# Loading ten small tables as runs of eight rows per partition instead of single rows

### What does this kernel compute?

```python
e = jnp.stack([tbl_0[ids[:, 0]], ..., tbl_25[ids[:, 25]]], axis=1)      # 2048 x 26 x 128, float32
all_emb = jnp.concatenate([bottom[:, None, :], e], axis=1)
gram = jnp.einsum('bfd,bgd->bfg', all_emb, all_emb)
z = gram[:, triu_i, triu_j]                                              # 351 pairs
h = jnp.concatenate([z, bottom], axis=1)
h = jnp.maximum(h @ W_top1 + b_top1, 0.0)                                # 479 -> 512
h = jnp.maximum(h @ W_top2 + b_top2, 0.0)                                # 512 -> 256
y = h @ W_top3
```

### What does the change do?

A table's source is viewed so that partition p holds the rows 8p to 8p+7, which lie together in memory, where it held the rows p, p+125, p+250 and so on. The load is issued as two DMAs, of 112 and of 13 partitions, and ScalarE waits for both. The constants that the ids are compared with follow the new order of the rows. `V` is 1000, `VP` 125, `VC` 8.

```diff
+RAW_PARTS = slice(0, 112), slice(112, VP)
...
             def load_raw(n):
                 wait(sp, part_lo, n - 1)
-                sp.dma_start(raw[:, n % 2, :, :], tables[PICKED[n]].rearrange("(c p) d -> p c d", p=VP))\
-                    .then_inc(raw_in[n % 2], 16)
+                rows_of = tables[PICKED[n]].rearrange("(p c) d -> p c d", p=VP)
+                for part in RAW_PARTS:
+                    sp.dma_start(raw[part, n % 2, :, :], rows_of[part, :, :]).then_inc(raw_in[n % 2], 16)
...
             def cut_high(n):
-                act.wait_ge(raw_in[n % 2], 16 * (n // 2 + 1))
+                act.wait_ge(raw_in[n % 2], 16 * len(RAW_PARTS) * (n // 2 + 1))
...
-    consts[:, P:] = np.arange(P)[:, None] + VP * np.arange(VC)[None, :]
+    consts[:, P:] = VC * np.arange(P)[:, None] + np.arange(VC)[None, :]
```

### Where does the old version spend its time?

How to read it: one execution, slowest core, us unless ns; L and a number is a source line. 1 busy time by engine, 2 the same in 40 slices (tenths; PEclk the granted TensorE clock), 3 DMA queues, 4 the chain that set the end, 5 groups by cost and what they waited for, 6 DMA issues and landing times.

```text
span 576.5 us, 14514 instructions
## 1 busy us (share of the span) xinstructions
PE 412.2 (71%) x6074; PEld 355.2 (62%) x6074; DVE 222.0 (39%) x437; ACT 156.3 (27%) x266; POOL 364.9 (63%) x532
## 2 busy tenths in 40 slices
PE   0476654959779595979859595866949579495887
PEld 0466642948558583858649483756728567295775
DVE  4546370614517161442716252233704227063110
ACT  0223430213403131213403232213312125032332
POOL 7986068861878458681868648783587817878001
PEclk9965775879869597787959697695967879697989
DMA  5544711720126101530117101441015301142110
GB/s 166 140 134 135 236 31 46 236 51 8 46 81 203 28 23 46 198 86 14 37 41 233 47 19 47 149 142 24 21 51 194 95 14 34 47 139 61 50 57 16
DMA packets 41207, 49.41 MB, mean 86 GB/s; under 512 B 20932, under 2 KB 33409, under 8 KB 40150
## 3 DMA queue, kind: packets, MB, share of 16 engines
q1 hardware_dynamic: 32644, 31.68, 17.6%
q0 software_dynamic: 8512, 17.25, 11.1%
q10 hardware_dynamic: 18, 0.01, 0.0%
HBM read 38.42 MB, written 10.49 MB: 85 GB/s over the span
## 4 chain that ended last, share of the span: by engine, by line
PE 54%; issue 20%; DMA 10%; DVE 8%; another core or an unknown queue 4%; ACT 3%; SPq 1%; DVEq 0%; ACTq 0%
PE turn_ps L360 19%; PE gram_ps L375 14%; DMA work<-tbl 9%; DVE onehot L568 7%; PE mlp_ps L403 7%; PE turn_ps L346 5%; PE mlp_ps L414 5%; PE mlp_ps L389 3%; DVE parts L586 1%; ACT feat L465 1%; ACT parts L528 1%; PE mlp_ps L420 1%; SPq L228 1%; DMA scratch_last<-gram 0%
## 5 line engine op out<-in xcount | busy, mean ns | idle before, releaser
L316 POOL DMA_INDIRECT rows<-tbl,idx x262 | 263.6, 1006 | 169.7 <-PE gram_ps L375 104.0
L360 PE MATMUL turn_ps<-onehot,parts 125*128 125x256 f32 x1232 | 195.6, 320 | 71.2 <-issue 34.1
L360 PEld LDWEIGHTS turn_ps<-onehot,parts 125*128 125x128 f32 x1232 | 180.8, 226 | 81.4 <-issue 53.6
L568 DVE TENSOR_SCALAR onehot<-ids,const 125x512 fp32r<-125x512 f16 (+1 forms) x384 | 169.0, 512 | 106.4 <-remote 45.2
L375 PE MATMUL gram_ps<-feat 128*27 128x27 f32 x4096 | 83.8, 207 | 71.4 <-issue 66.9
L375 PEld LDWEIGHTS gram_ps<-feat 128*27 128x27 f32 x4096 | 62.8, 117 | 98.1 <-issue 95.6
L465 ACT ACTIVATE feat<-turn_ps 128x512 f32<-128x512 f32 (+2 forms) x80 | 78.5, 1025 | 132.7 <-PE turn_ps L346 111.7
L579 DVE COPY gram<-gram_ps 128x432 f32<-128x432 f32 x32 | 29.4, 920 | 201.7 <-PE gram_ps L375 148.6
L320 POOL MEMSET spacer<- 128x256 f32 x262 | 99.2, 379 | 0.1
L476 ACT ACTIVATE feat<-turn_ps 128x256 f32<-128x256 f32 (+1 forms) x96 | 45.6, 584 | 174.9 <-PE turn_ps L360 86.7
L346 PE MATMUL turn_ps<-const,rows 128*128 128x128 f32 x278 | 49.7, 306 | 17.7 <-DMA rows<-tbl,idx 12.7
(11 more groups left out here) (17 smaller groups left out, 57.6 us busy)
## 6 DMA issues: line engine op xcount, KB each, us to landing
ids<-idx_cols SPq DMA_DIRECT2D x7, 1280.0 KB
scratch<-gram SPq DMA_DIRECT2D x7, 864.0 KB
work<-tbl SPq DMA_DIRECT2D x10, 500.0 KB
rows<-tbl,idx POOLq DMA_INDIRECT x262
scratch<-gram SPq DMA_DIRECT2D x7, 416.0 KB
pairs<-scratch SPq DMA_DIRECT2D x84, 29.2 KB
rows<-bottom SPq DMA_DIRECT2D x16, 64.0 KB, 1.9
ids<-idx_cols SPq DMA_DIRECT2D x1, 1024.0 KB
```

The lines of the kernel that those rows point to most:

```text
L316: pool.indirect_dma_start(rows[t][:, j, :], None, tables[TABLE_AT[j - 1]], bass.IndirectOffsetOnAxis(ap=idx[t][:, j - 1:j], axis=0)).then_ ...
L360: last = pe.matmul(turn_ps[:, n % RING, 2 * a:2 * a + 2, :], parts[:, x, m, c, :], onehot[g % HOT][:, c, a * NB:(a + 1) * NB], start=(c == ...
L568: last = dve.tensor_scalar(onehot[g % HOT][:, c, 0:len(group) * NB], ids16[0:VP, (group.start - X0) * NB:(group.stop - X0) * NB], const[0: ...
```

### What were the times without the change?

| what | value |
|---|---|
| time, median of 3 runs | 574.19 us (573.09 to 580.17) |
| profiled execution: its own time / span in the trace | 578.37 us / 576.5 us |
| granted TensorE clock, mean | 0.802 |
| PE busy | 412.2 us (71%) |
| VectorE busy | 222.0 us (39%) |
| ScalarE busy | 156.3 us (27%) |
| GpSimd busy | 364.9 us (63%) |
| raw loads in the chain that ended last (`DMA work<-tbl`) | 9% of the span |

### What happened to the run time?

New time over old: 0.9688, so faster.

| | before | after |
|---|---|---|
| time, median of the runs | 579.33 us (573.09 to 585.4, 10 runs) | 561.1 us (555.7 to 564.68, 10 runs) |
| ratio, 95% interval | | 0.9688 (0.9639 to 0.9738) |
| profiled execution: own time / span | 578.37 / 576.5 us | 564.58 / 562.8 us |

The change made the kernel about 3.1% faster. The two profiled executions differ by 13.7 us of span.

What follows compares the result with a forecast made beforehand. The head was bound by a load, cut and subtraction loop of 10.6 us per two tables, afterwards by engines at about 7.5; five pairs 15.5 plus first table 2, less 2 to 3: 574 - 15 = 559 us, range 550 to 568.

Steps and rivals of the forecast that it cites:

- After the change the engines set the pace: In the head: with faster raw loads, TensorE and VectorE bound a pair of tables, about 7.5 us against 10.6.
- The pair of tables: Head, per two tables: TensorE's products 2 x 3.75 us, VectorE's comparisons 4.30 and subtractions 2.5; about 7.5 us.
- five pairs 15.5 us, the first table 2 us: Head's saving: five pairs of tables give 15.5 us, the earlier first table perhaps 2 us.
- A load: One raw table's load after the change, estimated at 4.5 us from a 256 KB ids load that took 4.7.
- 2 to 3 us by the gathers' pace and a lower granted clock: Give-back in the head: GpSimd's gathers at about 1.5 us each and a lower clock take 2 to 3 us.
- the prediction's way to a slower kernel: First block: raw packets stretch each of 34 gathers by 1 us or more, end at about 585 us; slower 0.05.

### Why was the prediction right?

559 us was forecast (550 to 568) and 561.1 measured: faster by 3.1%. The forecast took 15 us off 574.19, the median of three runs; over ten runs the kernel before took 579.33, and the change took 18.2 off that. So it is partly luck that 559 came within 2 us: the saving was forecast 3 us too small, from a start 5 us too low.

**The main cause** of the gain is that the load of a raw table (1,000 rows, 500 KB, cut by ScalarE and VectorE before TensorE can use it) went at the pace of a few DMA engines, about five by its rate. Cut into loads of 112 and 13 partitions it runs on more of them, and a table takes 3.83 us in place of 5.34. Three kernels show it. With the loads cut into 112 and 13 partitions but the old single rows of 512 bytes, the time was 561.34 us, ratio 0.976 (0.9704 to 0.982). With the runs of 4 KB but one load of 125 partitions it was 572.38 us, ratio 0.997 (0.9915 to 1.002). With the cut at 124 and 1, also in 4 KB runs, it was 585.12 us, ratio 1.018 (1.0124 to 1.0238). From the starts of ScalarE's cuts of the second and the tenth table, eight tables apart:

| kernel | partitions of the two loads | fullest engine, KB (partitions per engine x 4 KB) | us a table |
|---|---|---|---|
| before | 125 | 25 x 4 = 100, if five engines | (63.17 - 20.44) / 8 = 5.34 |
| long runs alone | 125 | 100, if five | (61.10 - 18.52) / 8 = 5.32 |
| 124 and 1 | 124, 1 | 31 x 4 to 32 x 4 = 124 to 128, if four | (74.55 - 22.21) / 8 = 6.54 |
| split in two, but single rows of 512 bytes | 112, 13 | 7 x 4 + 4 = 32, if sixteen and thirteen | (46.45 - 14.59) / 8 = 3.98 |
| the change | 112, 13 | 7 x 4 + 4 = 32, if sixteen and thirteen | (45.28 - 14.61) / 8 = 3.83 |
| the change, loads after the second left out | | | (44.55 - 16.45) / 8 = 3.51 |

In the first three rows the fullest engine moves 19.2 to 20.0 GB/s, the rate that the queue of these loads has an engine over the whole run (31.68 MB in 17.6% of sixteen engines' 576.5 us, 19.5 GB/s). There the time goes with the load of the fullest engine, not with the length of the runs or the number of DMAs. With 112 and 13 the loads no longer set the pace, so 3.83 us only bounds them: 500 KB in that time is 134 GB/s, at least seven engines at 19.5. No run shows the engines one by one; five and four are worked out from the rates, and sixteen and thirteen are not shown.

The Trainium skill (DMA: Bandwidth & Descriptors, on why a DMA increments its semaphore by 16) has a DMA take the largest count up to 16 that divides its outer dimension: 5 for 125, 4 for 124, 16 for 112, 13 for 13. The paces of the loads of 125 and of 124 partitions agree with it; that of 112 and 13 does not speak against it, and no run here shows the 16. The Trainium skill (same page, its specifications) wants 512 bytes or more in a transfer for the full rate; with 23,894 packets in place of 32,644 the queue's share of the engines' time stayed at 17.6%, which agrees too.

**"After the change the engines set the pace"** was right. With the loads after the second table left out altogether, the last table's products started only 1.2 us earlier (47.46 against 48.62 us), although ScalarE's wait for loads halved from 26.9 to 13.4 us; a table then took 3.51 us, so the loads still cost 0.3 us of 3.83. The pair of tables was put at 7.5 us and took 7.7, in part by luck. The 7.5 was TensorE's, two sets of products at 3.75 us; after the change the ten sets took 24.1 us in all, 4.8 a pair. The busiest engine was VectorE, 27.2 of 32.0 us between 13 and 45 us (TensorE 22.0), and the prediction had it at 6.8 us a pair.

**The sum** was "five pairs 15.5 us, the first table 2 us". From the first cut to the last the stretch shrank from 47.8 to 32.5 us, by 15.3; the first cut came 2.6 us earlier (15.35 to 12.76). Both terms hold. A load was put at 4.5 us; two in the chain of waits of the kernel after took 5.25 and 3.76.

**The step that was mis-sized and half wrong** is what is given back, "2 to 3 us by the gathers' pace and a lower granted clock". The clock did the reverse: it was granted, on average, at 0.75 of full speed between 15 and 63 us before, and at 0.95 between 13 and 45 us after. In these rows, before and then after, the columns are the stretch, its length, busy time of PE, PEld, DVE, ACT and POOL (instructions), granted clock, DMA share and GB/s:

```profile
15.00:63.00 48.00, 31.01 (x156) 28.57 (x156) 28.78 (x50) 16.47 (x20) 35.30 (x50) 0.75 0.50 141
```

```profile
13.00:45.00 32.00, 22.01 (x145) 21.05 (x145) 27.22 (x44) 15.83 (x20) 29.05 (x37) 0.95 0.62 182
```

The gathers were not stretched by 1 us each, as the prediction's way to a slower kernel had it: the last of the 34 of block 0 started 2.6 us later (52.98 to 55.56 us). But the shorter head (the last table's products started 17.0 us earlier) moved the first group of pairwise products beside them, where it took 6.2 us with gaps of 0.3 to 0.5 us in TensorE's issue, against 1.72 us alone before. This is the 4 us by which the gain shrinks in the traces: 17.9 us where the group starts (69.62 to 51.70), 13.5 us where the transposes behind it do (71.27 to 57.82), 13.7 at the end. With a shorter filler between the gathers, so that they ended at 50.4 us, the group took 1.27 us without a gap. That kernel showed no gain from it (ratio 0.978 to the kernel before, on another chip), so what the gaps cost at the end stays open. The medians differ by 18.2 us where the two traces give 13.7, since the two profiled runs lie 4.4 us nearer to each other than the medians do. Whether the 4 us are lost in the other runs too is therefore not shown.

### What carries over to other kernels?

Where a load is slower than its size explains, divide its bytes by the time and by the rate of one engine: a small whole number, as the five here, is a reason to look at the divisors of its outer dimension. Cutting off a remainder (112 and 13 for 125) spread the load here; a cut that left a poor divisor (124 and 1) made it worse. Before longer runs are credited with a gain, run them alone. And an engine's wait that is left after such a change is not yet worth anything: price it by leaving the awaited work out.

### What did the runs show of the hardware?

- TensorE's products got cheaper as the loads got shorter. The ten sets of products of the tables took 33.7 us at 6.54 us a table, 31.9 and 30.7 at 5.34 and 5.32, 25.8 and 24.1 at 3.98 and 3.83, and 24.4 at 3.51. The granted clock goes with it in most sets: in the kernel before, sixteen products took 3.75 us at 0.50, the lower level (1.2 GHz), after an idle time of 4.14 us; in the kernel after, 32 took 4.01 us, 2.0 for sixteen, at 1.00, the upper level (2.4 GHz), after 1.81 us. The idle time just before a set does not decide it: in the kernel before, sets took 3.75 and 3.78 us after 1.86 and 1.00 us. Nor does the recorded clock explain all: the first set of the kernel before took 3.75 us, and the first 32 products of the kernel after 6.22, where 1.00 is recorded.
- Beside GpSimd's gathers TensorE's stream of small products breaks, after the first 40 or so, into runs of about five with issue gaps of 0.3 to 0.5 us between them. In the changed kernel the gaps ended at 56.97 us and the gathers at 56.84; with the single rows kept and the loads cut, at 56.58 and 56.5. A group between two blocks' gathers, at 58.86 us, has none. Which resource the two share no run shows.
